# Which conv chunks run by three taps while x loads, a lagging third chunk, and later constants

## The edit

The two chunks by three taps are 0 and 1 in place of 1 and 2, and the third chunk, by minimal filtering, is 2 in place of 0. Its groups run four steps behind: group 0 of chunk 2 follows group 4 of the plain chunks, and groups 4 to 7 follow the last plain pieces. VectorE transforms the x blocks of a group at the group's first plain piece. The eight constants are issued after x block 24 in place of block 6. The xs and xp buffers start 2048 bytes lower, because chunk 2's place in qkv_raw is now written last of the three. The amount of matmul work and of transferred data is the same.

```diff
--- before.py
+++ after.py
@@ -56,11 +56,18 @@
 OFF_BIASA = RING + 24576
 OFF_JUNK = OFF_BIASA + 2048
 
-PIECES = [(oc, g) for g in range(8) for oc in (1, 2, 0)]
+PLAIN = (0, 1)
+LAG = 4
+PIECES = []
+for step in range(8 + LAG):
+    if step < 8:
+        PIECES += [(oc, step) for oc in PLAIN]
+    if step >= LAG:
+        PIECES.append((2, step - LAG))
 PIECES += [(oc, g) for oc in range(3, QC) for g in range(8)]
 NPC = len(PIECES)
-PLAIN = (1, 2)
-MIN_OC = [0] + list(range(3, QC))
+MIN_OC = list(range(2, QC))
+PLAIN_END = [PIECES.index((PLAIN[-1], g)) + 1 for g in range(8)]
 W_COUNT = [sum(oc not in PLAIN for oc, g in PIECES[:p + 1])
            for p in range(NPC)]
 
@@ -163,9 +170,9 @@
     junk = sb("junk", OFF_JUNK, (128, 512), BF16)
 
     xt = sb("xt", XT, (128, DC * 4 * TH), BF16)
-    xs = [sb(f"xs{i}", REG1 + 6144 + i * 4128, (128, T + 2), F32)
+    xs = [sb(f"xs{i}", REG1 + 4096 + i * 4128, (128, T + 2), F32)
           for i in range(NXS)]
-    xp = [sb(f"xp{i}", REG1 + 6144 + NXS * 4128 + i * 2080, (128, T + 2),
+    xp = [sb(f"xp{i}", REG1 + 4096 + NXS * 4128 + i * 2080, (128, T + 2),
              BF16) for i in range(NXP)]
     wraw = [sb(f"wraw{i}", RING + i * 5120, (128, 3 * NP * 128), BF16)
             for i in range(NSLOT)]
@@ -273,7 +280,7 @@
 
     def tensor_prog(e):
         def plain_piece(p, oc, g):
-            raw, b0 = wraw[p % NSLOT], 4 + 2 * (oc - 1)
+            raw, b0 = wraw[p % NSLOT], 4 + 2 * oc
             e.wait_ge(wraw_ld[p % NSLOT], 16 * (p // NSLOT + 1))
             for c in range(NP):
                 dc = g * NP + c
@@ -293,13 +300,13 @@
         def min_piece(p, oc, g):
             raw, ab = wraw[p % NSLOT], wab[p % NSLOT]
             e.wait_ge(sem["wab_v"], W_COUNT[p])
-            if oc == 0:
+            if oc == 2:
                 e.wait_ge(sem["xt_v"], 4 * NP * (g + 1))
             elif g == 0:
                 if oc == 3:
                     e.wait_ge(sem["cd_a"], 4)
                 else:
-                    e.wait_ge(sem["conv_v"], 2 * max(oc - 3, 1))
+                    e.wait_ge(sem["conv_v"], 2 * (oc - 3))
             for c in range(NP):
                 dc = g * NP + c
                 for comp in range(4):
@@ -528,14 +535,14 @@
         for dc in range(DC):
             e.wait_ge(xs_ld[dc % NXS], 16 * (dc // NXS + 1))
             if dc >= NXP:
-                e.wait_ge(sem["piece_t"], 3 * ((dc - NXP) // NP) + 2)
+                e.wait_ge(sem["piece_t"], PLAIN_END[(dc - NXP) // NP])
             e.activation(xp[dc % NXP][:, :], xs[dc % NXS][:, :], AF.Copy
                          ).then_inc(sem["xp_a"], 1)
         e.wait_ge(sem["const_ld"], 128)
         for oc in PLAIN:
-            e.wait_ge(sem["piece_t"], 21 + oc)
+            e.wait_ge(sem["piece_t"], PIECES.index((oc, 7)) + 1)
             for h in range(2):
-                e.activation(raw_ap(oc, h), pbank(4 + 2 * (oc - 1) + h),
+                e.activation(raw_ap(oc, h), pbank(4 + 2 * oc + h),
                              AF.Identity, bias=convb[:, oc:oc + 1], scale=1.0
                              ).then_inc(sem["cd_a"], 1)
         for k, oc in enumerate(MIN_OC):
@@ -700,11 +707,11 @@
                          ).then_inc(sem["conv_v"], 1)
 
         for p, (oc, g) in enumerate(PIECES):
+            if oc == PLAIN[0]:
+                for dc in range(g * NP, (g + 1) * NP):
+                    x_transform(dc)
             if oc in PLAIN:
                 continue
-            if oc == 0:
-                for dc in range(g * NP, (g + 1) * NP):
-                    x_transform(dc)
             w_transform(p)
             if oc >= 3 and g == 1:
                 conv_evac(oc - 3)
@@ -943,7 +950,7 @@
             e.dma_start(out=xs[dc % NXS][:, :],
                         in_=xT[dc * 128:(dc + 1) * 128, :]
                         ).then_inc(xs_ld[dc % NXS], 16)
-            if dc == NXS:
+            if dc == 24:
                 for sbuf_t, dram_ap in (
                         (mask4, mask_d), (convb, convb_d), (bqs, bq_d),
                         (bks, bk_d), (bos, bo_d), (probs, probs_d),
```

## The program it belongs to

```python
x = conv1d(inputs, conv_w, padding="SAME") + conv_b   # 3 taps, 4096 -> 3072 channels
q, k, v = split(x, 3)                                 # 1024 channels each
# per head: qh = q wq + bq ...; causal softmax attention inside blocks of 128 tokens
o = attention(q, k, v) @ wo + bo
x = layernorm(inputs + o @ proj_w + proj_b)
x = layernorm(x + x @ W.T + b + low_rank(x))
```

## The kernel as it stood

| | before |
|---|---|
| time, median of 3 runs | 1551.21 us (1549.88 to 1551.94) |
| the profiled execution, its own time | 1548.65 us |
| its span, slowest core | 1547.1 us |
| cores, fastest to slowest | 1531.0 to 1547.1 us |
| TensorE busy | 1470.6 us (95%) |
| VectorE busy | 764.0 us (49%) |
| ScalarE busy | 269.0 us (17%) |
| three-tap matmuls (L284), 384 of them | 90.3 us, 395 ns of one |
| x block (xs), 32 DMA of 513.0 KB | 19.3 us from issue to landing |
| weight piece (wraw), 192 DMA of 384.0 KB | 4.7 us from issue to landing |

### One profiled run, no edit

How to read it: one execution, slowest core, us unless ns; L and a number is a source line. 1 busy time by engine, 2 the same in 40 slices (tenths; PEclk the granted TensorE clock), 3 DMA queues, 4 the chain that set the end, 5 groups by cost and what they waited for, 6 DMA issues and landing times.

```text
span 1547.1 us, 20110 instructions; the slowest of 8 cores (1531.0 to 1547.1 us)
## 1 busy us (share of the span) xinstructions
PE 1470.6 (95%) x7216; PEld 670.2 (43%) x7216; DVE 764.0 (49%) x1321; ACT 269.0 (17%) x687; POOL 141.8 (9%) x256
## 2 busy tenths in 40 slices
PE   5989999999999999999999998669999999999996
PEld 2434444444444444444443444325444444444442
DVE  5777666666657666663343975442121221121144
ACT  2222000000000000001463644212010010010034
POOL 1011111111111111112000000000000000000000
PEclk9999999999999999999999999889999999999998
DMA  8886777777767767769964356770426337337347
GB/s 206 216 217 118 114 113 114 115 116 115 113 112 115 116 115 115 114 111 155 176 109 117 104 170 119 169 161 1 70 54 122 67 58 122 59 64 123 55 155 281
DMA packets 64675, 188.19 MB, mean 122 GB/s; under 512 B 6594, under 2 KB 6722, under 8 KB 64578
## 3 DMA queue, kind: packets, MB, share of 16 engines
q0 software_dynamic: 42448, 130.04, 51.4%
q1 hardware_dynamic: 22130, 56.85, 10.9%
HBM read 300.12 MB, written 16.78 MB: 205 GB/s over the span
## 4 chain that ended last, share of the span: by engine, by line
PE 85%; DMA 9%; DVE 3%; issue 1%; ACT 1%; SPq 1%; ACTq 0%; DVEq 0%; POOLq 0%
PE psB L313 19%; PE psA L313 18%; PE psB L481 14%; PE psA L481 14%; PE psA L440 5%; DMA xs<-xT 4%; PE psA L406 4%; PE psA L418 2%; PE psB L461 2%; DMA bias_a<-projb 2%; PE psA L430 2%; PE psB L284 2%; DMA wraw<-cw 2%; DMA bias_b<-projb 2%; PE psB L491 1%
## 5 line engine op out<-in xcount | busy, mean ns | idle before, releaser
L481 PE MATMUL psA<-wfs,x1ta 128*128 128x512 bf16 x1024 | 228.2, 379 | 0.0
L481 PE MATMUL psB<-wfs,x1tb 128*128 128x512 bf16 x1024 | 226.2, 379 | 0.0
L676 DVE TENSOR_TENSOR w<-wraw 128x512 f32<-128x512 bf16 x176 | 121.6, 691 | 190.6 <-DMA wraw<-cw 188.7
L313 PE MATMUL psA<-xt,wraw 128*128 128x512 bf16 x704 | 212.5, 379 | 1.6 <-DVE wab L680 1.6
L313 PE MATMUL psB<-xt,wraw 128*128 128x512 bf16 x704 | 211.3, 379 | 1.3 <-DVE wab L680 1.3
L313 PE MATMUL psB<-xt,wab 128*128 128x512 bf16 x704 | 209.4, 379 | 0.0
L313 PE MATMUL psA<-xt,wab 128*128 128x512 bf16 x704 | 209.4, 379 | 0.0
L891 POOL DMA_DIRECT2D wraw<-cw x192 | 101.5, 529 | 605.0 <-PE psA L313 254.4
L481 PEld LDWEIGHTS psB<-wfs,x1tb 128*128 128x128 bf16 x1024 | 100.3, 98 | 120.7
L481 PEld LDWEIGHTS psA<-wfs,x1ta 128*128 128x128 bf16 x1024 | 99.5, 98 | 117.4
L440 PE MATMUL psA<-pjw,a 128*128 128x512 bf16 x512 | 120.2, 387 | 21.0 <-DVE res L754 16.9
(11 more groups left out here) (109 smaller groups left out, 1070.4 us busy)
## 6 DMA issues: line engine op xcount, KB each, us to landing
wraw<-cw POOLq DMA_DIRECT2D x192, 384.0 KB, 4.7
wfs<-Wp POOLq DMA_DIRECT2D x32, 1024.0 KB, 9.7
xs<-xT SPq DMA_DIRECT2D x32, 513.0 KB, 19.3
xst<-xn SPq DMA_DIRECT2D x16, 1024.0 KB, 6.9
out<-stg SPq DMA_DIRECT2D x32, 512.0 KB, 4.2
pjw<-projw POOLq DMA_DIRECT2D x8, 1024.0 KB, 46.2
wqb<-wq POOLq DMA_DIRECT2D x4, 512.0 KB, 11.8
wkb<-wk POOLq DMA_DIRECT2D x2, 1024.0 KB, 24.2
```

The source lines that it names most:

```text
L313: mm = e.matmul(pbank((oc % 2) * 4 + comp), w, xt_ap(dc, comp), start=(dc == 0), stop=(dc == DC - 1))
L481: mm = e.matmul(pbank(half * 4 + t), x1t_tile(half, dc, t), wfs[n % NWS][:, i * 512:(i + 1) * 512], start=(dc == 0), stop=False)
L676: e.tensor_add(w02[:, :], raw[:, 0:n], raw[:, 2 * n:3 * n]).then_inc(sem["w02_v"], 1)
```

## Measured

Change in run time: +0.34%.

The change makes the kernel slower. In runs side by side it took 1555.16 us (median) against 1549.61 us before; the ratio is 1.0034, with a 95% interval of 1.0023 to 1.0044. The forecast was 1545 us.

A forecast was written before the change was run, and what follows sets the result against it. The prediction took TensorE to be fed by x and weight transfers; at a DMA share of 0.93 the first 24 pieces end near 127 us, plus 6 us waits 133 us, 7 us earlier; it took 6 us: 1545 us, range 1537 to 1554.

The forecast's parts named there:

- The DMA share: x and weight loads of the first 24 pieces: DMA would keep 0.93 of its rate, ending them near 127 us before waits.
- 10.9 us of transfer work: Each of the first four groups, one filtered piece removed: 10.9 us of DMA against 10.4 us of matmuls.
- The sum and its base: End of the first 24 pieces: near 127 us, with 6 us of waits 133 us, 7 us earlier than before.
- The rival: Last x blocks: share stays 0.86, block 27 comes 10.9 us earlier, 13.8 us of matmuls left behind it; 1556 us; slower 0.15.
- 2 us for constants that hold the last blocks: Last x blocks, within the slower case: constants issued after block 24 hold them 2 us more.
- VectorE and the held blocks: x loads: VectorE no longer holds x blocks while waiting for filtered weights, where a piece takes 12.25 us to land.
- The constants: Block 7, issued at 20.30 us behind the constants, lands in 16.75 us; moving them to block 24 returns part of that.

## Looking back

### Why the prediction was wrong

**The main cause.** For the first four groups of x blocks, each 10.4 us of matmuls has to be fed by transfers that take longer than that (13.4 us on the cores that end last); before, there were 13.85 us of matmuls to fill the same wait. TensorE therefore waited more for x early (the mean over the cores went from 4.2 to 9.2 us), and the four filtered pieces moved back, 13.8 us of matmuls, were done where TensorE was busy anyway. The convolution matmuls ended 5.0 us later, and the kernel was 0.34% slower. With the lag set to zero and all else of the change kept, the kernel took 1549.49 us against 1550.38 us of the kernel before; with a lag of two, 1553.35 us; with the lag of four kept and the constants put back early, 1557.22 us. That shows the lag to be the cause.

**The DMA share.** The step that failed is the assumption that the DMA engines would keep a share of 0.93, so that the 24 pieces would end near 133 us; no reason was given for a rise. In each pair of cores one gets the lower transfer rate and waits more (a starved core). From 20 to 80 us the share of such a core was 0.86 before (core 1) and 0.82 after (core 0). From x block 7 to x block 19, three groups, the copies of the starved cores came 14.7 us per group before and 13.4 us after: taking a filtered piece out of a group removed 3.45 us of matmuls and sped the x blocks up by 1.3 us. The chain of core 0 after the change shows it, with nothing but landings and transforms one after the other:

```profile
12.78 22.08 DMA xs<-xT
...
34.95 0.69 DVE xt L672
...
37.57 17.44 DMA xs<-xT
...
55.10 0.69 DVE xt L672
...
57.73 18.28 DMA xs<-xT
...
77.64 8.34 PE psB L291 x30
```

A buffer comes round in about 20.2 us (37.57 to 57.73), so six of them give four blocks in 13.4 us, while two plain pieces are multiplied in 10.4 us. The prediction set 10.9 us of transfer work against these 10.4 us; at the share of 0.82 that was measured, 10.9 us of work take 13.3 us. Why the share fell when there was less to move is not shown.

**The sum and its base.** The prediction built a good case from an ideal start (127 us, plus 6 us of waits) and set it against a measured 140 us. It does not say where 127 us comes from; 13.6 us and eight groups of 13.2 us of transfer work at a share of 0.93 give it. On one scale (first matmul, 110.8 us of matmuls, waits, and the rest) the slowest core before has 13.6 + 110.8 + 9.9 + 6.1 = 140.4 us; after, 15.5 + 110.8 + 9.7 + 6.3 = 142.3 us. The 6 us of rest (before, at most 3.5 us of it is low clock, by the granted 0.81 and 0.84 from 30 to 50 us) was mostly left out: 13.6, 110.8 and 6 us leave 2.6 us of it in the 133 us. And the waits did not shrink. Moreover, the core profiled before was one of the four with the lower transfer rate, with 9.9 us of waits; the four other cores waited 1.0 us for x before and 6.8 us after, where there was nothing to win.

**The rival came true.** The prediction's strongest way to slower was that block 27 comes 10.9 us earlier while 13.8 us of matmuls more are left behind it, for 1556 us. The ScalarE copy of block 27 started 9.4 us earlier (108.4 to 99.0 us, mean of the cores), and the last plain matmul ended 8.8 us earlier (131.3 to 122.5 us). So 13.8 - 8.8 = 5.0 us of matmuls were left over, which is the whole loss, and the kernel took 1555.16 us. This case had a chance of 0.15. It needed only that the share does not rise, and should have been the likeliest. That its 1556 us came so near is partly luck: it also had 2 us for constants that hold the last blocks, and with the constants put back early, under the full lag, the kernel was not faster (1557.22 us), while the blocks gained less than the 10.9 us it gave them.

**VectorE and the held blocks.** The prediction said that VectorE would no longer hold x blocks while it waits for filtered weights. For the first groups that is so, but it did not gain enough: block 15 was copied at 58.7 us in place of 63.9 us, 5.2 us earlier, and TensorE asked for it earlier by three filtered pieces, or 10.4 us. From the fifth group on VectorE has filtered weights to wait for again: on the slowest core a weight piece issued at 67.91 us took 11.19 us to land, and the next x block on the chain was issued behind it, at 83.81 us.

**The constants.** The gap that follows block 7 was put down in part to the constants that are issued before it. Block 7 was issued 9.0 us earlier after the change (20.9 to 11.9 us, mean), yet its copy started only 1.8 us earlier (35.8 to 34.0 us), as the DMA engines were full with work already issued: their share from 10 to 20 us was 0.95 or more on every core, before and after. With no lag and late constants the kernel was not faster beyond the interval (0.9985 to 1.0004).

**Interleaving.** The Trainium skill, Perfetto Trace Analysis, section Optimization Strategy, says of kernels whose most-contended engine changes over time that interleaving the regimes may help. The traces agree, from the other side: the change pulled apart a transfer-bound stretch and a matmul-bound one that had been interleaved, and it cost 5 us.

**What stays open.** With two thirds of four early weight pieces left unloaded under the full lag, 6.3 us less of transfer work, the median fell to 1550.20 us, which is almost all of the loss. The one execution with a trace took 1551.95 us, and there the waits were shorter by 2.5 us, which fits its gain of 2.7 us. What gave the other executions some 2 us more was not traced.

### What to carry to other kernels

Matmuls that need no new data are worth most where an engine would otherwise wait for data; moving them behind the load wins only if the load speeds up by more than the matmuls moved. Compare both numbers at the DMA share and the buffer round trip that the profile shows, here a group of four blocks in 13.4 us against 10.4 us of matmuls. Set a forecast against the same sum of the kernel before, and look at all cores, since the slowest one may be the core with the lower transfer rate of its pair.

### What the runs showed of the hardware that was not expected

The two cores of a pair do not get the same rate while x and the weights stream. From 20 to 80 us core 0 moved 240 GB/s and core 1 217 GB/s before; after the change it was 222 and 243 GB/s. Which core of a pair is the slower one changes from one execution of the same kernel to the next: after the change cores 0 and 1 took 1552.3 and 1536.4 us in one and 1542.7 and 1550.4 us in another. The starved cores, those with the lower rate, waited 7.5 us for x before and the others 1.0 us, and the starved cores end last (1543.3 to 1547.1 us against 1531.0 to 1538.0 us before).

The Trainium skill, HBM Reference, section Specifications (TRN2), says that the two cores of a domain share its bandwidth, and that a DMA-bound change should be benchmarked with the pair active. The traces fit the sharing, as a core with a high rate has a neighbour with a low one in every pair of both traces. The page gives each core about the same share when both stream; here the split was uneven, 240 to 217 GB/s as written, and the measurement decides.

The eight issues of the constants took SyncE 10.6 to 12.5 us when they started at 8 to 10 us, right behind the first x blocks, and 4.2 to 7.3 us in the changed kernel, where they started at 66 to 75 us. One x issue on the slowest core took 6.63 us after the change (at 83.81 us), where most took 0.33 us. It cost little: TensorE waited 0.2 us for the block behind it. On core 3 such an issue took 9.6 us, and TensorE waited 1.3 us near 105 us. Why an issue can take so long is not shown.
